# High and low halves of a feed-forward network's inner values: from GpSimd to ScalarE and VectorE

## The edit

In all units ScalarE writes the high half of each SiLU product (`hid[0]`), one tile behind the SiLUs, and VectorE subtracts for the low half. For the first GELU ScalarE writes the high half in units 0 to 2, behind the slot's two GELUs, VectorE keeps it in the last unit, and VectorE makes the low half in all. GpSimd makes none. The two semaphores of the last unit are merged with those of the others.

```diff
--- before.py
+++ after.py
@@ -204,7 +204,6 @@
         s_y, s_yc = sem("y_ready"), sem("y_copied")
         s_gu, s_silu, s_h = sem("gate_up_ready"), sem("silu_done"), sem("h_done")
         s_hhi, s_hlo = sem("pre_hi"), sem("pre_lo")
-        s_lhi, s_llo = sem("last_pre_hi"), sem("last_pre_lo")
         s_h1, s_g1, s_h2, s_g2 = sem("h1_ready"), sem("gelu1_done"), sem("h2_ready"), sem("gelu2_done")
         s_w3, s_w3c = sem("w3_ready"), sem("w3_scaled")
         s_low, s_flag = sem("low_halves_reduced"), sem("flag_ready")
@@ -448,9 +447,7 @@
                         if PLACE[u, kind, 1][1]:
                             wait_freed(*PLACE[u, kind, 1][1])
                     for k in range(NM):
-                        if u == U - 1:
-                            pe.wait_ge(s_llo, first + k + 1)
-                        elif n == 0:
+                        if u == U - 1 or n == 0:
                             pe.wait_ge(s_hlo, 2 * NM * u + first + k + 1)
                         for y in banks:
                             for i in range(2):
@@ -547,18 +544,24 @@
                     if i >= 2:
                         act.wait_ge(s_h, i - 1)
                     fn(silu[:, i % 2], f_2[f][:, 0, :], ACT.Silu, scale=sc1[:, n:n + 1]).then_inc(s_silu, 1)
-                    if u == U - 1:
-                        for k in range(max(n - 1, 0), n if n < NM - 1 else NM):
-                            act.wait_ge(s_h, NM * u + k + 1)
+                    for k in range(max(n - 1, 0), n if n < NM - 1 else NM):
+                        act.wait_ge(s_h, NM * u + k + 1)
+                        if u:
                             act.wait_ge(s_h1, 2 * u)
-                            fn(hid[0][:, k * TU:(k + 1) * TU], pre[:, (2 * NM * u + k) % 4], ACT.Copy).then_inc(s_lhi, 1)
+                        fn(hid[0][:, k * TU:(k + 1) * TU], pre[:, (2 * NM * u + k) % 4], ACT.Copy).then_inc(s_hhi, 1)
                 elif kind == "h1":
                     act.wait_ge(s_h1, 2 * u + n + 1)
                     for i in range(2):
                         k = 2 * n + i
                         p = 2 * NM * u + NM + k
-                        act.wait_ge(*((s_llo, k + 1) if u == U - 1 else (s_hlo, p - 3)))
+                        act.wait_ge(s_hlo, p - 3)
                         fn(pre[:, p % 4], f_2[f][:, i, :], ACT.Gelu, scale=sch1[:, k:k + 1]).then_inc(s_g1, 1)
+                    if u < U - 1:
+                        for k in (2 * n, 2 * n + 1):
+                            act.wait_ge(s_g1, NM * u + k + 1)
+                            if u:
+                                act.wait_ge(s_h2, 2 * u)
+                            fn(gel[0][:, k * TU:(k + 1) * TU], pre[:, k % 4], ACT.Copy).then_inc(s_hhi, 1)
                 elif kind == "h2":
                     act.wait_ge(s_h2, 2 * u + n + 1)
                     if u:
@@ -691,15 +694,15 @@
                         dve.wait_ge(s_hlo, p - 3)
                     stt(out=pre[:, p % 4], in0=f_2[f][:, 1, :], scalar=sc2[:, n:n + 1], in1=silu[:, i % 2],
                         op0=ALU.mult, op1=ALU.mult).then_inc(s_h, 1)
-                    if u == U - 1:
-                        for k in range(max(n - 1, 0), n if n < NM - 1 else NM):
-                            last_low_half(hid, 0, k)
-                elif kind == "h1" and u == U - 1:
+                    for k in range(max(n - 1, 0), n if n < NM - 1 else NM):
+                        low_of_value(hid, u, 0, k)
+                elif kind == "h1":
                     for k in (2 * n, 2 * n + 1):
-                        dve.wait_ge(s_g1, NM * u + k + 1)
-                        dve.wait_ge(s_h2, 2 * u)
-                        nc.vector.tensor_copy(gel[0][:, k * TU:(k + 1) * TU], pre[:, k % 4]).then_inc(s_lhi, 1)
-                        last_low_half(gel, NM, k)
+                        if u == U - 1:
+                            dve.wait_ge(s_g1, NM * u + k + 1)
+                            dve.wait_ge(s_h2, 2 * u)
+                            nc.vector.tensor_copy(gel[0][:, k * TU:(k + 1) * TU], pre[:, k % 4]).then_inc(s_hhi, 1)
+                        low_of_value(gel, u, NM, k)
                 elif kind == "w3":
                     if u == 0:
                         dve.wait_ge(s_last, 16 * 3)
@@ -708,10 +711,10 @@
                         dve.wait_ge(s_out[u % 2], 16 * (u // 2))
                     tt(outt[:, u % 2], f_v[f], s3[:].unsqueeze(1).to_broadcast([P, NCU, D]), ALU.mult).then_inc(s_w3c, 1)
 
-            def last_low_half(pair, first, k):
+            def low_of_value(pair, u, first, k):
                 hi, lo = (y[:, k * TU:(k + 1) * TU] for y in pair)
-                dve.wait_ge(s_lhi, first + k + 1)
-                tt(lo, pre[:, k % 4], hi.bitcast(F32), ALU.subtract).then_inc(s_llo, 1)
+                dve.wait_ge(s_hhi, 2 * NM * u + first + k + 1)
+                tt(lo, pre[:, k % 4], hi.bitcast(F32), ALU.subtract).then_inc(s_hlo, 1)
 
             def low_half(n):
                 _, stage, (hi, lo) = raw[n]
@@ -810,17 +813,6 @@
                         c = (u % HALVES) * NCU
                         tt(kkv[:, u % 2, n, :, 0, :], kkv[:, u % 2, n, :, 1, :], kappa[:, c:c + NCU].unsqueeze(2).to_broadcast([P, NCU, P]),
                            ALU.mult).then_inc(s_kk, 1)
-                    if kind in ("gu", "h1") and u < U - 1:
-                        for k in ([n] if kind == "gu" else [2 * n, 2 * n + 1]):
-                            (hi, lo), made, used, first = (hid, s_h, s_h1, 0) if kind == "gu" else (gel, s_g1, s_h2, NM)
-                            hi, lo = (y[:, k * TU:(k + 1) * TU] for y in (hi, lo))
-                            p = 2 * NM * u + first + k
-                            pool.wait_ge(made, NM * u + k + 1)
-                            if u:
-                                pool.wait_ge(used, 2 * u)
-                            tt(hi, pre[:, p % 4], ones[:].to_broadcast([P, TU]), ALU.mult).then_inc(s_hhi, 1)
-                            pool.wait_ge(s_hhi, p + 1)
-                            tt(lo, pre[:, p % 4], hi.bitcast(F32), ALU.subtract).then_inc(s_hlo, 1)
                 if slot == FIRST_SLOT:
 
                     pool.wait_ge(s_hi, NPROJ // 2)
```

## The program it belongs to

```python
def _tlin(x, w, s):
    return jnp.einsum('bsi,oi->bso', x, w) * s
h = jax.nn.silu(_tlin(x, w1_w, w1_s)) * _tlin(x, w2_w, w2_s)
h = jax.nn.gelu(_tlin(h, h1_w, h1_s), approximate=False)
h = jax.nn.gelu(_tlin(h, h2_w, h2_s), approximate=False)
return _tlin(h, w3_w, w3_s)
...
x = x + _layernorm(_L0_attn_ref(_layernorm(x, axis=-1), ...), axis=-1)
x = x + _layernorm(_L0_ffn_ref(_layernorm(x, axis=-1), ...), axis=-1)
```

## Where the time went without the edit

| | |
|---|---|
| time, median of 3 runs | 215.9 us (215.18 to 216.28) |
| profiled execution, slowest core (core 1) | span 213.9 us; its own time outside the span was not recorded |
| spans of the 8 cores | 211.0 to 213.9 us |
| busy, TensorE matmul / weight load | 189.1 us (88%) / 163.3 us (76%) |
| busy, VectorE / ScalarE / GpSimd | 138.5 us (65%) / 83.2 us (39%) / 91.7 us (43%) |
| chain that ended last | TensorE 64%, VectorE 16%, issue 6%, GpSimd 5%, DMA 4%, ScalarE 2% |
| TensorE busy in 80 to 125, 125 to 168, 168 to 190 us | 42.65 of 45, 40.80 of 43, 18.54 of 22 us |

### One profiled run, no edit

How to read it: one execution, slowest core, us unless ns; L and a number is a source line. 1 busy time by engine, 2 the same in 40 slices (tenths; PEclk the granted TensorE clock), 3 DMA queues, 4 the chain that set the end, 5 groups by cost and what they waited for, 6 DMA issues and landing times.

```text
span 213.9 us, 8384 instructions; the slowest of 8 cores (211.0 to 213.9 us)
## 1 busy us (share of the span) xinstructions
PE 189.1 (88%) x3609; PEld 163.3 (76%) x3609; DVE 138.5 (65%) x383; ACT 83.2 (39%) x194; POOL 91.7 (43%) x141
## 2 busy tenths in 40 slices
PE   7196979998999997999999969999999989689960
PEld 2095868887889885789999858899989858489960
DVE  2527497999767997643785575544585873816652
ACT  2233344333333334454443253633233534139420
POOL 1066565888874213636421126766210183910011
PEclk9759699999999999999999999999999999969996
DMA  6899400000000000000000001000000000000011
GB/s 130 219 312 233 128 5 3 3 3 3 5 5 3 3 6 2 3 3 0 3 3 3 3 0 29 3 3 3 5 3 3 3 28 0 3 0 0 0 31 29
DMA packets 5830, 6.54 MB, mean 31 GB/s; under 512 B 544, under 2 KB 3872, under 8 KB 5792
## 3 DMA queue, kind: packets, MB, share of 16 engines
q1 hardware_dynamic: 5792, 5.98, 10.6%
HBM read 5.45 MB, written 0.52 MB: 28 GB/s over the span
## 4 chain that ended last, share of the span: by engine, by line
PE 64%; DVE 16%; issue 6%; POOL 5%; DMA 4%; ACT 2%; SPq 1%; POOLq 0%; DVEq 0%; ACTq 0%
PE ps L284 10%; PE ps L285 9%; PE ps L326 8%; PE ps L385 6%; PE ps L313 5%; PE ps L373 5%; DMA kkv<-w_qk 4%; PE ps L344 4%; PE ps L283 4%; PE ps L431 4%; PE ps L353 3%; DVE pm L745 3%; DVE pds L735 2%; DVE wt L752 2%; PE ps L466 2%
## 5 line engine op out<-in xcount | busy, mean ns | idle before, releaser
L735 DVE TENSOR_TENSOR pds<-pds,table 128x128 f32<-128x128 f32 x32 | 15.3, 479 | 28.5 <-ACT pds L586 28.3
L790 POOL TENSOR_TENSOR root<-ve,minus_half 128x2 f32<-128x2 f32 x16 | 11.3, 705 | 49.4 <-DVE ve L646 40.3
L586 ACT ACTIVATE pds<-ps 128x320 f32<-128x320 f32 (+1 forms) x32 | 13.6, 424 | 39.9 <-PE ps L330 29.2
L745 DVE TENSOR_TENSOR pm<-ps,table 128x512 f32<-128x512 f32 x32 | 21.9, 684 | 2.6 <-PE ps L385 2.2
L326 PE MATMUL ps<-pm,kkv 128*32 128x128 f32 x512 | 21.1, 283 | 2.0 <-DVE pm L745 2.0
L752 DVE TENSOR_TENSOR wt<-ps,table 128x512 f32<-128x512 f32 x32 | 21.7, 678 | 0.4 <-PE ps L385 0.4
L811 POOL TENSOR_TENSOR kkv<-kkv,table 128x256 f32<-128x256 f32 x16 | 9.9, 624 | 21.9 <-ACT kkv L536 18.4
L326 PEld LDWEIGHTS ps<-pm,kkv 128*32 128x32 f32 x512 | 12.3, 110 | 8.5 <-issue 7.7
L284 PE MATMUL ps<-gel_lo,wh_hi 128*128 128x256 f32 x64 | 16.4, 293 | 0.0
L373 PE MATMUL ps<-qs,kt 32*128 32x128 f32 x256 | 16.3, 324 | 0.0
L285 PE MATMUL ps<-gel_hi,wh_hi 128*128 128x256 f32 x64 | 16.1, 289 | 0.0
(11 more groups left out here) (125 smaller groups left out, 539.3 us busy)
## 6 DMA issues: line engine op xcount, KB each, us to landing
table<-tables SPq DMA_DIRECT2D x1, 580.0 KB, 8.4
kkv<-w_qk SPq DMA_DIRECT2D x2, 256.0 KB, 6.4
kkv<-w_kv SPq DMA_DIRECT2D x2, 256.0 KB, 7.8
gel<-w SPq DMA_DIRECT2D x2, 256.0 KB, 8.3
pre<-h SPq DMA_DIRECT2D x2, 256.0 KB, 7.4
oe<-h SPq DMA_DIRECT2D x2, 256.0 KB, 7.4
x<-h SPq DMA_DIRECT2D x2, 256.0 KB, 8.8
out<-outt SPq DMA_DIRECT2D x4, 128.0 KB, 2.1
```

Of the source, the lines that this page charges most:

```text
L586: fn(pds[:, n % 8, 0:w], x_v[:, 0:w], ACT.Copy).then_inc(s_pdc, 1)
L735: tt(p_part, p_part, gain[:, c * P:(c + 1) * P], ALU.mult).then_inc(s_pg, 1)
L745: tt(pm[:, n % 2], a_v, lower, ALU.mult).then_inc(s_m, 1)
```

## Timing with the edit

New time over old: 0.9861, so faster.

The changed kernel takes 213.23 us (212.64 to 213.72, four runs) against 215.9 us (215.18 to 216.28). The ratio is 0.9861, 95% interval 0.983 to 0.9892: faster by 1.4%, where 215.0 us was forecast with a range from 213.3 us. Two executions among all that are told of here (232.86 us of the kernel before, 235.98 us of one experiment) were 17 and 20 us longer, with a mean granted clock of 0.81 to 0.89 in some of their cores, and the times and ratios leave them out.

A forecast was written before the change was run, and what follows sets the result against it. TensorE was taken to bound the kernel, so only places where it stands count: -1.5 (xn) - 0.7 (clock) + 0.9 + 0.4 (losses) = -0.9 us, giving 215.0 us, range 213.3 to 216.9.

The forecast's parts named there:

- the losses: Near 175.80 us and in unit 0 near 89 us: new low halves delay VectorE's masked weights, 0.9 and 0.4 us.
- The clock: Behind TensorE's idle gap near 187 us: the gap shrinks and the low clock may ease, 0.7 us gained.
- the earlier end of xn: Last unit's normalisation, around 184 us: VectorE without GpSimd's pairs beside it has xn ready about 1.5 us earlier.
- in the middle TensorE is full: Middle of the span: TensorE's bars are nearly full, so GpSimd's 24 pairs for units 0 to 2 are mostly off the path.
- the four pairs hold GpSimd ahead of the last unit's root: Around 184 us: GELU pairs hold GpSimd until 184.15, then root and normalisation follow; TensorE waits 2.39 us.
- a fifth of a mean over 24 us: Last 24 us, clock 0.86: the 0.7 us estimate is a fifth of the 3.4 us that 0.14 of 24 us makes.
- The first loss: At 175.80 us, last SiLU slot: two low halves and a ScalarE round trip delay VectorE's masked weights 0.9 us.
- The second loss: Unit 0, near 89 us: the same order of operations may cost 0.4 us.
- The rival named in the prediction: All twelve slots: in-order queues delay evictions and masks 0.2 us each, gap at 187 us stays: 217.2 us; slower given 0.22.

## Afterwards

### Why the prediction was wrong: the place of the gain held, and the sizes of the losses, the clock and the gain were all off to the same side

**The main cause.** The kernel is 2.7 us faster (215.9 to 213.23 us) because GpSimd no longer runs four pairs of operations, the high and low halves of unit 2's GELU values, beside VectorE's layer norm of the last unit. With those four pairs alone moved the kernel took 212.58 us, with all the others moved and these four left 216.29 us. While GpSimd ran them, VectorE's operations between SBUF tiles were held up: the residual add took 0.96 us and then 0.43, two Newton steps 0.56 and 0.57 and then 0.16 each, the normalising pair 1.40 and then 0.60. These are the operations that TensorE stands and waits for; its wait fell from 2.39 to 0.61 us, and the low clock that followed that wait in six of eight cores did not come. With GpSimd making four pairs of the same size from a constant, for nobody, the changed kernel went to 217.94 us and the long durations came back.

**The step that failed** is the size of each term of the sum. The largest miss is the losses: 1.3 us were forecast and 0.55 us came. The clock was put at 0.7 us and gave 1.2 us, the earlier end of xn at 1.5 us and gave 1.84 us. All three errors go the same way, 1.6 us together. In the losses the path was wrong as well: the forecast had VectorE's masked weights come late by 0.9 us, and TensorE's wait for them stayed as it was (0.24 and 0.25 us); what came late was an eviction in ScalarE's queue.

**Forecast: in the middle TensorE is full, so most of the moved work is off the path.** Right. Twenty of the 24 pairs bring no gain; between 80 and 107 us both kernels take 26.71 us. VectorE's attention operations did become shorter (the scaling of `pds` by the gain from a mean of 479 to 395 ns), and this brought nothing there. GpSimd makes one reciprocal root for each layer norm of each unit, and its start is a mark in every trace: no distance between these marks got shorter from 80 to 167 us.

**Forecast: xn is ready about 1.5 us earlier.** The mechanism was right and it was read from two durations of the same operation, 1.40 us with and 0.60 us without GpSimd beside it. Only these 0.80 us had a row; the Newton steps and the add were named and given no size of their own. In clock time xn ended at 186.27 in place of 187.78 us, but from a start that was already 0.34 us later. Counted as the sum counted it, apart from the loss ahead of it, the gain is 0.24 + 1.6 = 1.84 us. The undersized part is in the stretched operations. Counted from the start of each to the start of what follows it, the add gave back 0.66 us, the two Newton steps 0.40 and 0.41, xn 0.80 and the one that computes the variance term 0.24 (its own duration fell from 0.41 to 0.17), together 2.51 us, and the two new low halves cost 0.67 us, from the start of the first to the statistics, in place of 0.84. The prediction also had the four pairs hold GpSimd ahead of the last unit's root. They did not: the root started 0.08 us behind the variance term before and after.

**Forecast: the low clock may ease, 0.7 us.** The mechanism was right and the size too small by 0.5 us. It was taken as a fifth of a mean over 24 us, with no row behind the fifth. It could have been read core by core: before the change the two cores without the low clock took 18.45 us from the last unit's second norm to unit 2's last norm, the six others 19.32 to 19.87 us. It did not ease in part, it went away: the granted clock was 1.00 in all eight cores after. With the idle time of the kernel before filled by nine more warm-up products and nothing else changed, it also stayed at 1.00 in all eight cores, and the time fell by 1.2 us. The drop is therefore tied to the 2.4 us of idle TensorE, and a wait of 0.6 us does not bring it.

**Forecast: loss of 0.9 us at 175 us and 0.4 us at 89 us.** The first loss is real but 0.55 us, in all eight cores (12.72 to 13.27 us from the mark of unit 1's last norm to that of the last unit's norm behind attention). The engine was misnamed too. The new wait of TensorE is for ScalarE (`oe` is a tile evicted from PSUM):

```profile
174.85 0.26 ACT L606 ACTIVATE oe<-ps 128x128 f32<-128x128 f32 x1
...
175.16 0.42 PE L343 MATMUL ps<-pds,e_sum 32*32 32x128 f32 x8 [0.65 <-ACT oe L606]
```

The high-half copies stand ahead of this eviction in ScalarE's queue, and the last of them (174.53 us) waits for VectorE's SiLU product (174.02 to 174.49 us). So two in-order queues are chained, and TensorE pays 0.65 us, less what VectorE had gained just before: in core 1 its product on `pds` starts 6.88 us in place of 7.15 us behind unit 1's last GpSimd root. When TensorE starts the attention's output projection, 0.46 of the 0.55 us are there (176.62 and 176.88 us, 9.51 and 9.97 us behind that root). The other 0.09 us is GpSimd's root, which starts 0.17 us behind VectorE's variance term in place of 0.08, here after 12.56 us without work. The second loss, 0.4 us in unit 0, did not come at all. The loss at 175 us goes with the pairs other than unit 2's GELU pairs: with these four alone moved the distance between the two roots stayed at 12.72 us, with the twenty others moved it was 13.27 us.

**The sum.** By the marks: +0.55 - 0.24 - 1.6 = -1.3 us, and -0.9 to -1.4 us of clock, so -2.2 to -2.7 us, against -0.9 us forecast and -2.67 us measured. No term had the wrong sign; gain and clock were too small and the losses too large, and the three errors added. The rival named in the prediction was that evictions and masks come late in all twelve slots, by 0.2 us each, while the gap stays. That adds up to 2.4 us and 218.3 us, not to the 217.2 us that it was given. An eviction did come late in one slot, to an extent that reached the end, and in the others no mark moved.

The Trainium skill, "SBUF — State Buffer", section "Who interferes with whom", says that a VectorE instruction with two SBUF inputs contends with a GpSimd instruction that reads SBUF, that `tensor_scalar` may do so too, and that one with a single SBUF input outside the two-port modes does not. The trace agrees with that rule. The add and the Newton step of `ve` and `root` are stretched, and the normalising of an SBUF tile too (1.40 and 0.60 us); the normalising that reads PSUM took 0.73 us with and without a GpSimd pair beside it, and the statistics 0.49 and 0.48 us.

### What to carry to other kernels

Work that an idle engine does "for free" is charged where it runs beside a critical stretch of another engine: compare the durations of one operation in two places of a trace before costing a move, and ask first which few of the moved instructions lie beside a place where TensorE stands. Here 4 of 24 pairs made all of the gain. Moving only those took 212.58 us and moving all 213.23 us; these are medians of four runs each, whose ranges overlap (212.07 to 212.84 and 212.64 to 213.72 us), but the stretch in which the other twenty pairs cost time is 12.72 and 13.27 us long in every core, so 0.55 us is the safer figure. A wait of TensorE has a second price, the clock behind it, that is read from the cores where it was not paid; where the wait can't be shortened, filling it with idle products gives back the clock alone (1.2 us here). One such wait is left: at about 126 to 128 us TensorE stands for 1.98 or 1.99 us in every core of every kernel here, and in the cores where the clock fell behind it the distance between the marks around it is 29.7 in place of 28.1 us. Whether filling it pays was not tried.

### What was not expected of the hardware

- How strongly small operations are hit: a Newton step on 128 x 2 values takes 0.16 us alone and 0.56 us beside GpSimd. It ends with the GpSimd operation that it runs beside, to 0.02 us: the two Newton steps at 185.55 and 186.34 us, GpSimd's operations at 185.53 and 186.33 us. So the price of a small operation here is what is left of GpSimd's (0.61 to 0.73 us each), whatever its own size. Three operations of that stretch, of 0.16, 0.16 and 0.17 us by themselves, took 0.56, 0.57 and 0.41 us, 1.05 us more together.
- Whether the clock falls behind one and the same idle time differs by core: behind a wait of 2.4 us it fell in six of eight cores before, and in eight of eight with the four pairs given back; behind 3.8 us in eight of eight; behind 0.4 to 0.7 us in none of 24. The same six traces hold two more waits in each of their 48 cores: behind 1.98 or 1.99 us it fell in 20 of 48, behind 1.52 or 1.53 us in none of 48.
